# A state-space block with an MXFP4 linear layer: 32-row decays, and a reordered end of the program

## What was changed

The decays of a pair are sixteen matmuls with 32 output rows each, where there were eight with 64. At the end of the program the gate of the last block is applied for each half of the channels separately, with semaphores of their own for the loads of each half; the first half is gated and projected before the second is loaded, into banks that are free by then. The bias of the last block enters TensorE's accumulation as a product with the identity, and GpSimd no longer adds it. At four places in TensorE's program, 12, 16, 60 and 14 products are made whose result nobody reads. In the reciprocal root on GpSimd two operations change places.

```diff
+        def wot_bank(b, i):
+            return ps[i][:, :, 0:D] if b == NBLK - 1 else psG.rearrange("p (s d) -> p s d", s=2)
+
+        def ffn_bank(b, i):
+            return ps[0 if i else 2][:, :, 0:D] if b == NBLK - 1 else psG.rearrange("p (s d) -> p s d", s=2)
...
+        ld_e = [sem("ld_e0"), sem("ld_e1")]
...
                     for s in range(2):
                         sync.dma_start(YO[half][:, ct, s * P:(s + 1) * P],
-                                       pairs[half * 2 + s, :, 0:16, :]).then_inc(ld_y, 16)
-                    sync.dma_start(YD[half][:, ct, :], yd_d[b][ct * P:(ct + 1) * P, cols]).then_inc(ld_y, 16)
+                                       pairs[half * 2 + s, :, 0:16, :]).then_inc(ld_e[ct], 16)
+                    sync.dma_start(YD[half][:, ct, :], yd_d[b][ct * P:(ct + 1) * P, cols]).then_inc(ld_e[ct], 16)
...
-            def e_gate(b, p, i):
+            def e_gate(b, p, ct, i):
 
                 cols = slice(i * HT, (i + 1) * HT)
-                dve.wait_ge(ld_y, y_loaded(b))
-                e_then(v_.tensor_tensor(YO[i], YO[i], ECS[:, :, cols], ALU.mult), f"yo{i}")
-                e_then(v_.tensor_tensor(YO[i], YO[i], YD[i], ALU.add), f"yd{i}")
+                y = YO[i][:, ct, :]
+                dve.wait_ge(ld_e[ct], (6 if ct else 8) * 16)
+                e_then(v_.tensor_tensor(y, y, ECS[:, ct, cols], ALU.mult), f"yo{ct}{i}")
+                e_then(v_.tensor_tensor(y, y, YD[i][:, ct, :], ALU.add), f"yd{ct}{i}")
...
+            t = NBLK - 1
+            e_gate(t, 1, 0, 0)
+            e_gate(t, 1, 0, 1)
             c_out(NBLK - 2, 1)
-            t = NBLK - 1
-            e_gate(t, 1, 0)
-            e_gate(t, 1, 1)
+            e_gate(t, 1, 1, 0)
+            e_gate(t, 1, 1, 1)
...
+                g_.tensor_scalar(ve, var, EPS, None, ALU.add).then_inc(steps.sem, 1)
                 g_.tensor_scalar(shift, mean, -1.0, None, ALU.mult)
-                g_.tensor_scalar(ve, var, EPS, None, ALU.add).then_inc(steps.sem, 1)
...
-            for i in range(2):
-                c_bias(NBLK - 1, i)
...
                 for sub in range(NSUB):
-                    for half in range(2):
-                        c8 = sub * 2 + half
-                        i = mm(out_t[half * Q:(half + 1) * Q, sub], RS[e][:, c8, :],
+                    for r in range(4):
+                        c8, rows = sub * 2 + r // 2, slice(r % 2 * 32, r % 2 * 32 + 32)
+                        i = mm(out_t[r * 32:(r + 1) * 32, sub], RS[e][:, c8, rows],
                                RM[e][:, c8, :].rearrange("r (h l) -> r h l", h=2), start=True, stop=True)
...
+            def e_project(i, ct):
+                pe.wait_ge(e_dve.sem, e_dve.after(f"gate{ct}{i}", 0))
+                for s in range(2):
+                    x = mm(wot_bank(NBLK - 1, i)[:, s, :], YO[i][:, ct, s * P:(s + 1) * P], WOT[:, ct, :],
+                           start=ct == 0, stop=ct == 1)
+                if ct:
+                    x.then_inc(c_pe.sem, 1)
+
+            def unread(n):
+
+                for _ in range(n):
+                    mm(psT[:, 0:D], WALL[:, 0, 0, 0, 0, :], UT[1][:, 0, 0, 0:D], start=True, stop=True)
+
+            def e_bias(i):
+
+                for s in range(2):
+                    mm(ffn_bank(NBLK - 1, i)[:, s, :], ident, FB[:, :], start=True, stop=False)
...
             pe.wait_ge(c_dve.sem, c_dve.after("out0", last - 1))
+            pe.wait_ge(b_act.sem, b_act.after("lm", NG - 1))
+            unread(12)
             c_transpose(last - 1, 1)
             c_linear(last - 1, 1)
+            pe.wait_ge(f_dve.sem, f_dve.after("b1", pair_turn(last, NP - 1, True)))
+            e_project(0, 0)
+            pe.wait_ge(f_dve.sem, f_dve.after("c1", pair_turn(last, NP - 1, True)))
+            e_project(1, 0)
+            pe.wait_ge(y_act.sem, y_act.after("ysb", NG - 1))
+            e_bias(0)
+            unread(16)
+            e_project(0, 1)
+            e_project(1, 1)
+            pe.wait_ge(e_dve.sem, e_dve.after("res0", 0))
+            e_bias(1)
+            unread(60)
             pe.wait_ge(c_dve.sem, c_dve.after("out1", last - 1))
-            c_project(last, 0)
-            pe.wait_ge(b_act.sem, b_act.after("lm", NG - 1))
-            c_project(last, 1)
-            pe.wait_ge(e_dve.sem, e_dve.after("res0", 0))
             c_transpose(last, 0)
             c_linear(last, 0)
-            pe.wait_ge(e_dve.sem, e_dve.after("res1", 0))
+            unread(14)
+            pe.wait_ge(b_act.sem, b_act.after("lm", NG - 1))
             c_transpose(last, 1)
             c_linear(last, 1)
```

More of the change, by code:

```diff
@@ L229, in build @@
         q_pool = Steps(sem("q_pool"), "xs0 clip0 xq0 xs1 clip1 xq1", lead=1)
-        e_dve = Steps(sem("e_dve"), "yo0 yd0 yx0 gate0 yo1 yd1 yx1 gate1 res0 stats0 aggr0 res1 stats1 aggr1 "
+        e_dve = Steps(sem("e_dve"), "yo00 yd00 yx00 gate00 yo01 yd01 yx01 gate01 "
[1 row of a table added]
                                     "amax0 expo0 step0 inv0 fac0 xs0 clip0 bits0 clamp0 up0 q0 xq0 "
@@ L247, in y_loaded @@
         def y_loaded(b):
-            return ((b + 1) * Y_DMAS + (2 if b == NBLK - 1 else 0)) * 16
+            return (b + 1) * Y_DMAS * 16
         def at(i):
@@ L396, in load_last @@
                         heads = ecs_d[b][k * (NH // 2):(k + 1) * (NH // 2)].unsqueeze(1)
-                        sync.dma_start(ECS[:, k, :], heads.broadcast_to([NH // 2, HD, T])).then_inc(ld_y, 16)
+                        sync.dma_start(ECS[:, k, :], heads.broadcast_to([NH // 2, HD, T])).then_inc(ld_e[0], 16)
                 for half in range(2):
@@ L619, in c_res @@
                 dve.wait_ge(c_pe.sem, c_pe.after(f"wot{i}", b))
-                v_.tensor_tensor(XR[i], psE[bank(b, i)], UC[:, 2 * i:2 * i + 2, :].rearrange("p s d -> p (s d)"), ALU.add
+                v_.tensor_tensor(XR[i].rearrange("p (s d) -> p s d", s=2), wot_bank(b, i), UC[:, 2 * i:2 * i + 2, :], ALU.add
                                  ).then_inc(c_steps(b)[0].sem, 1)
@@ L674, in c_out @@
             def c_out(b, i):
-                dve.wait_ge(n_pool.sem, n_pool.after(f"bias{i}", b))
+                if b < NBLK - 1:
+                    dve.wait_ge(n_pool.sem, n_pool.after(f"bias{i}", b))
                 dve.wait_ge(c_pe.sem, c_pe.after(f"ffn{i}", b))
-                v_.tensor_tensor(XR[i], psE[bank(b, i)], XR[i], ALU.add).then_inc(c_steps(b)[0].sem, 1)
+                x = XR[i].rearrange("p (s d) -> p s d", s=2)
+                v_.tensor_tensor(x, ffn_bank(b, i), x, ALU.add).then_inc(c_steps(b)[0].sem, 1)
             def e_then(ins, name):
@@ L681, in e_then @@
                 dve.wait_ge(e_dve.sem, e_dve.after(name, 0))
-            def e_gate(b, p, i):
+            def e_gate(b, p, ct, i):
                 cols = slice(i * HT, (i + 1) * HT)
-                dve.wait_ge(ld_y, y_loaded(b))
-                e_then(v_.tensor_tensor(YO[i], YO[i], ECS[:, :, cols], ALU.mult), f"yo{i}")
-                e_then(v_.tensor_tensor(YO[i], YO[i], YD[i], ALU.add), f"yd{i}")
+                y = YO[i][:, ct, :]
+                dve.wait_ge(ld_e[ct], (6 if ct else 8) * 16)
+                e_then(v_.tensor_tensor(y, y, ECS[:, ct, cols], ALU.mult), f"yo{ct}{i}")
+                e_then(v_.tensor_tensor(y, y, YD[i][:, ct, :], ALU.add), f"yd{ct}{i}")
                 dve.wait_ge(h_pool.sem, h_pool.after("xs", b))
-                e_then(v_.tensor_tensor(YO[i], YO[i], XC[p][:, :, cols], ALU.add), f"yx{i}")
+                e_then(v_.tensor_tensor(y, y, XC[p][:, ct, cols], ALU.add), f"yx{ct}{i}")
                 dve.wait_ge(a_pool.sem, a_pool.after("gz", b))
-                v_.tensor_tensor(YO[i], YO[i], GZ[p][:, :, cols], ALU.mult).then_inc(e_dve.sem, 1)
+                v_.tensor_tensor(y, y, GZ[p][:, ct, cols], ALU.mult).then_inc(e_dve.sem, 1)
             def e_quantised(b, i):
@@ L1602, in c_project @@
             def c_project(b, i):
[L1603 to L1606, removed]
+                pe.wait_ge(c_pool.sem, c_pool.after(f"gate{i}", b))
                 for s in range(2):
                     for ct in range(2):
-                        x = mm(psE[bank(b, i)][:, s * D:(s + 1) * D], YO[i][:, ct, s * P:(s + 1) * P], WOT[:, ct, :],
+                        x = mm(psG[:, s * D:(s + 1) * D], YO[i][:, ct, s * P:(s + 1) * P], WOT[:, ct, :],
                                start=ct == 0, stop=ct == 1)
                 x.then_inc(c_pe.sem, 1)
+            def e_project(i, ct):
[11 more added lines that the diff above has]
+                    mm(ffn_bank(NBLK - 1, i)[:, s, :], ident, FB[:, :], start=True, stop=False)
             def c_transpose(b, i):
@@ L1624, in c_linear @@
                 for s in range(2):
-                    dst = psE[bank(b, i)][:, s * D:(s + 1) * D]
+                    dst = ffn_bank(b, i)[:, s, :]
                     for k in range(KT):
                         for part in range(3):
-                            x = mm(dst, XQT[:, s * KT + k, :], WQT[:, k, part, :], start=k == 0 and part == 0,
```

(3 more changed lines are left out.)

## The program it belongs to

```python
xBCzA = layernorm(u) @ W_in.T                      # x, B, C, z, A of each token
xBC = causal_conv4(xBCzA[..., :CONV_DIM]) + conv_b
Adt = -softplus(A_log)                             # per token and head
Lmat = exp(segsum(Adt in chunks))                  # decays between tokens of a chunk
Y_diag = einsum('bclhn,bcshn,bhcls,bcshp->bclhp', C, B, Lmat, x)
states = einsum('bclhn,bhcl,bclhp->bchpn', B, decay_states, x)
S = S * exp(A_cum_end) + states                    # scan over the chunks
Y_off = einsum('bclhn,bchpn,bhcl->bclhp', C, S_before, exp(A_cum))
y = Y_diag + Y_off + D * x
r = u + (y * silu(z + z_bias)) @ W_out.T
out = r + mxfp4(layernorm(r), delta_act) @ mxfp4(weight, delta_w).T + bias
```

## Where the time went without the edit

| what | value |
|---|---|
| median of 3 runs | 1738.2 us (1732.62 to 1738.49) |
| profiled execution | 1734.76 us, span 1732.9 us |
| mean granted TensorE clock | 0.976 of full |
| busy: TensorE, VectorE, ScalarE, GpSimd | 93%, 81%, 77%, 72% |
| chain of waits: TensorE, VectorE, GpSimd, ScalarE | 66%, 11%, 10%, 8% |
| chain of waits on the decays' line L1525 | 4% |
| L1525, matmuls | 2048, 106.0 us busy, mean 225 ns |
| granted clock, 800 to 900 us | 1.00 |
| granted clock, 1690 to 1700, 1700 to 1710, 1710 to 1720, 1720 to 1733 us | 0.50, 0.55, 0.62, 0.63 |

### Profiler output for the unedited kernel

One profiled execution on the slowest core, in us unless ns is written; L12 is line 12 of the kernel. 1 busy time (PEld: TensorE's weight loads), 2 busy tenths in 40 slices (PEclk: granted clock), 3 DMA queues, 4 the chain that ended last, 5 costly groups with the idle time before them and its releaser, 6 DMA issues.

```text
span 1732.9 us, 82779 instructions
## 1 busy us (share of the span) xinstructions
PE 1613.8 (93%) x36130; PEld 1344.2 (78%) x36130; DVE 1401.3 (81%) x2632; ACT 1332.3 (77%) x2398; POOL 1242.5 (72%) x1226
## 2 busy tenths in 40 slices
PE   3797999999999999999999999999999999999984
PEld 2676888878788887878888787888878788887762
DVE  4677788788888878888887888888788888878776
ACT  5867788787887878788787878888787878877760
POOL 2455586877868687786868778786877777687751
PEclk8899999999999999999999999999999999999995
DMA  7000212113031211303131120313113031211211
GB/s 174 21 22 21 81 25 73 41 29 89 22 90 31 84 31 32 87 21 90 31 88 27 39 80 22 88 31 87 27 31 88 22 90 30 74 27 46 62 53 41
DMA packets 174122, 93.07 MB, mean 54 GB/s; under 512 B 78530, under 2 KB 169538, under 8 KB 173762
## 3 DMA queue, kind: packets, MB, share of 16 engines
q1 hardware_dynamic: 172498, 87.41, 18.4%
q10 hardware_dynamic: 1264, 0.38, 0.1%
HBM read 51.56 MB, written 36.18 MB: 51 GB/s over the span
## 4 chain that ended last, share of the span: by engine, by line
PE 66%; DVE 11%; POOL 10%; ACT 8%; issue 4%; DMA 1%; SPq 0%; ACTq 0%; POOLq 0%; DVEq 0%
PE ps L1485 33%; PE ps L1539 7%; PE ps L1468 6%; PE ps L1514 4%; PE ps L1525 4%; PE ps L1556 4%; POOL CC L892 3%; POOL BB L892 3%; PE ps L1609 3%; POOL XW L908 3%; DVE TAP L560 3%; PE ps L1628 2%; PE ps L1561 2%; ACT TAP L1178 2%; DVE CC L557 1%
## 5 line engine op out<-in xcount | busy, mean ns | idle before, releaser
L1485 PE MATMUL ps<-UT,WALL 128*128 128x260 f16 (+1 forms) x6912 | 865.2, 275 | 38.2 <-DVE TAP L560 36.3
L1485 PEld LDWEIGHTS ps<-UT,WALL 128*128 128x128 f16 x6912 | 649.9, 98 | 156.9 <-DVE TAP L560 43.9
L892 POOL TENSOR_TENSOR BB<-BB,TAP 128x512 f32<-128x512 f32 x256 | 332.6, 1299 | 247.2 <-DVE TAP L560 239.7
L892 POOL TENSOR_TENSOR CC<-CC,TAP 128x512 f32<-128x512 f32 x256 | 326.8, 1277 | 110.5 <-DVE TAP L560 104.5
L560 DVE SCALAR_TENSOR_TENSOR TAP<-ps,PAR,TAP 128x512 f32<-128x512 f32 x544 | 403.5, 742 | 0.0
L1170 ACT ACTIVATE BB<-ps,PAR 128x512 f32<-128x512 f32 x256 | 199.0, 777 | 233.2 <-PE ps L1485 232.0
L1178 ACT ACTIVATE TAP<-ps,PAR 128x512 f32<-128x512 f32 x544 | 372.9, 685 | 0.0
L557 DVE SCALAR_TENSOR_TENSOR CC<-ps,PAR,CC 128x512 f32<-128x512 f32 x256 | 191.9, 750 | 143.3 <-ACT TAP L1178 140.1
L557 DVE SCALAR_TENSOR_TENSOR BB<-ps,PAR,BB 128x512 f32<-128x512 f32 x256 | 191.1, 747 | 92.4 <-ACT TAP L1178 87.8
L1170 ACT ACTIVATE CC<-ps,PAR 128x512 f32<-128x512 f32 x256 | 200.8, 784 | 47.8 <-PE ps L1485 46.4
L1539 PEld LDWEIGHTS ps<-CC,BB 64*64 64x64 f32 x8192 | 145.7, 134 | 67.0 <-issue 57.2
(11 more groups left out here) (168 smaller groups left out, 2160.6 us busy)
## 6 DMA issues: line engine op xcount, KB each, us to landing
yo_d<-YSB SPq DMA_DIRECT2D x256, 64.0 KB
LNU<-in_L_attn_u SPq DMA_DIRECT2D x16, 512.0 KB, 4.8
yd_d<-YSB SPq DMA_DIRECT2D x256, 32.0 KB
EU<-ecs_d SPq DMA_DIRECT2D x32, 256.0 KB
YDO<-yo_d SPq DMA_DIRECT2D x128, 64.0 KB
EU<-in_L_attn_u SPq DMA_DIRECT2D x16, 512.0 KB, 4.5
out<-XRB SPq DMA_DIRECT2D x32, 256.0 KB, 2.2
YDO<-yd_d SPq DMA_DIRECT2D x30, 256.0 KB
```

What stands on the lines that cost most here:

```text
L892: g_.tensor_tensor(dst, dst, TAP[tile][:, :], ALU.add).then_inc(f_pool.sem, 1)
L1485: i = mm(dst, w[:, k, wp, :], utp[:, k, up, cols], start=n == 0, stop=n == KT * len(PARTS) - 1, skip_group_check=quadrant)
```

## Measured

New time over old: 0.9847, so faster.

The changed kernel takes 1708.85 us (median of 4, 1707.23 to 1712.97) where the kernel before takes 1737.43 us beside it: a ratio of 0.9847, 95% interval [0.9828, 0.9865]. Its profiled execution has a span of 1711.2 us, against 1732.9 us; it is the slowest of the four, so the two profiles differ by 21.7 us where the medians differ by 28.6 us.

The account below looks back on a forecast made before the run. TensorE was taken to bound the kernel, busy for 93% of the span and holding 66% of the chain of waits. 1738 - 16 (decays) - 7 (end) = 1715 us, range 1699 to 1733.

Parts of the forecast that it names:

- The mechanism: Decays on TensorE: 32-row products remove the gaps where the tile changes from 32 to 64 rows and back; 16 us.
- The gap: TensorE, either side of the decays: about 0.08 us each, 0.16 us x 256 = 41 us of its time.
- The share that arrives: Of the 41 us of TensorE's time, 40% shortens the run, 16 us; VectorE, ScalarE and GpSimd hold the rest.
- the slower rival: Decays: sixteen weight loads and products cost 0.1 us more in each than eight; 1757 us; chance of slower 0.05.
- The end: End of the program: gating by channel halves, scaling without GpSimd's bias, and full clock together save 7 us.
- the first term: End: gating first channels while the last rows load halves gates and products behind the last load; about 3.8 us.
- the gates by channels: Behind the last load: half of the 0.70 us gates and eight products of 3.77 us goes; about 3.8 us.
- VectorE without the bias beside it: End: VectorE's scaling takes 0.70 us without GpSimd's bias, 1.79 beside it; with its clip, 2 us go.
- the clock: Last twelve products, 2.76 us at the low clock: unread products should bring the full clock, saving 1.3 us.

## Afterwards

### Why the prediction was right, and which terms were off

I had said 1715 us, 1699 to 1733, faster by 16 us through the decays and by 7 us at the end. Measured were 1708.9 us against 1737.4 us. The mechanism held. The 16 us came near the measured 19.5 us in part by luck: they are the product of a gap that was too small and of a share that was too large.

- **The main cause is the change of tile width on TensorE.** By tile width I mean the number of output rows of a product; the kernel places two or four such products side by side. The states have 32 output rows, the first outputs 16 (placed every 32, so I count them as 32), the second outputs 32; the decays had 64. Behind the states TensorE left a gap of 0.13 us and behind the decays 0.16 us; with decays of 32 rows these gaps are 0.02 and 0.04 us, while the products themselves start over 0.19 us as before. Putting only the decays back to 64 rows in the changed kernel gives 1728.3 us, 19.5 us more. Changing only them in the old kernel gives 1715.9 us for 1736.6 us. Sixteen products of 64 rows and half the length keep the gaps (0.39 and 0.37 us from start to start) and take 1744.9 us, so more and shorter products do not close them. And where the new decays are followed by products of 128 rows, as in 2 of 16 pairs, they keep the old distance of 0.34 us, so it is the step from one width to the other that costs, and not the decays themselves. The Trainium skill, "TensorEngine Tiling (Array Packing)", section "Key Properties", says that mode switching requires a drain, and that going to another tile of the same mode does not. This case's trace agrees: the two groups of outputs, which keep the tile width, stand 0.24 us apart with 16 products in them, and each change to 64 and back cost 0.12 us that is gone.
- **The gap was mis-sized.** I took 0.08 us on either side, 41 us in all. By my own 0.21 us for the products, the 0.35 us of the decays already left 0.14 us behind them alone. What went is 0.12 us behind the states (256 times), and 0.12 us plus 0.02 us in the first outputs where these follow at once (14 of 16 pairs of a block, by the order of the program): by estimate 31 + 31 = 62 us of TensorE's time. I had also called the two groups of outputs alike but for their operands; the first has products of 16 rows, the second of 32, which changed nothing in the forecast.
- **The share that arrives was mis-sized the other way.** I took 40%, which followed from no row; 19.5 of 62 us are 31%. TensorE went from 97.6 to 94.1 us busy in 100, and its part of the chain of waits from 66% to 36%, with GpSimd's from 10% to 24% and VectorE's from 11% to 21%. When GpSimd added its taps on half of the columns only, the changed kernel took 1655.5 us and the old one 1703.0 us, 47.5 us apart; less 9.2 us for the end, if it is worth as much there, the decays were worth 38 us. So about 19 of the 42 us that are missing waited behind GpSimd's additions and what they hold up. The other 24 us did not arrive even then, with the chain on TensorE for 75% and on ScalarE and VectorE for 20%, and no run shows why; TensorE's stops without a wait, told below, are one candidate.
- **A part of the slower rival may be real.** I had priced the doubled number of weight loads and products at 26 us if nothing else changed. Sixteen products of 64 rows and half the length cost 16.5 us over eight (1744.9 against 1728.3 us). How much of this the changed kernel pays inside its net gain is not shown, since its sixteen products keep their length and start over 0.19 us as the eight did.
- **The end came out at its sum, but the first term took another way.** Forecast were 3.8 us for the gates by channels, 2.0 us for VectorE without the bias beside it, 1.3 us for the clock. The traces show 3.4, 2.0 and 1.4 us, and 7.5 us in all from the last outputs on; the changed kernel with old decays took 1728.3 us, 9.2 us less than before, with an interval (0.9936 to 0.9972) that holds 7.5 us. I had let half of four gates of 0.70 us and of the products' 3.77 us go, which is 3.3 and not 3.8 us. In fact the products left the chain, and eight gates on half the channels, 0.44 us each and not 0.35, took their place.
- **GpSimd's addition held VectorE up, as forecast.** VectorE's scaling took 1.79 us beside GpSimd's additions and 0.70 us without them, the clip behind it 1.37 and 0.43 us. In the old kernel with the new decays the same two additions, 2.57 us together, met two operations of 0.17 us, and these took 1.18 and 1.27 us. The Trainium skill, "SBUF — State Buffer", section "SBUF: two separate sides", calls the port pair that VectorE and GpSimd share an exclusive lock: of two operations that both need it, the one that starts first has it for its whole instruction. The trace agrees for the two short operations: each began about 0.1 us or less behind the start of an addition and ended with it. The scaling of 1.79 us began with an addition of 1.3 us and took 1.09 us longer than alone, somewhat less than a whole addition.
- **The unread products bring back the clock, but they are the smallest term.** With them the last twelve products take 1.50 us, without them 2.76 us, and the granted clock of the last 11 us is 0.81 for 0.64; over the whole kernel the two versions took 1708.9 and 1708.3 us, no difference that can be measured. The twelve products of the first half took 2.74 us even with them, since TensorE had stood idle for 1.9 us ahead of them; this is hidden behind VectorE, whose second half ends at 1705.1 us. With the old decays two groups of them, 4.4 us, even lay on the chain of waits.

What stays open: in all versions with sixteen products TensorE idles more with no wait shown. From 120 to 1600 us these idle times sum to 0.5 us in the old kernel, 5.7 us with sixteen products of 64 rows, 14.6 us with the new decays alone and 15.0 us after the change. All idle time of TensorE in this stretch grew from 42.3 to 71.4 us, so that half of the growth has no wait beside it. One of the stops falls inside a group, behind 15 of its 16 products. The matmul rows of TensorE's timeline after the change:

```profile
1213.58 0.40 PE L1572 MATMUL ps<-MM,XD 128*32 128x64 f32 x15
1215.44 0.22 PE L1572 MATMUL ps<-MM,XD 128*32 128x64 f32 x1 [1.45 <-issue]
```

and the longest piece without a wait in the chain of waits after:

```profile
715.86 4.69 issue
```

In these 4.69 us it is GpSimd that stands still, while TensorE runs; TensorE had stopped for 1.76 us up to 713.13 us and took 2.35 and 2.33 us for the next two groups of twelve products, which take 1.48 us elsewhere. The supply of instructions would be a candidate (the instruction queue moved 4.95 MB for 4.67 MB), but the amount alone does not do it: sixteen products of 64 rows moved the same 4.95 MB and idled 5.7 us. No run took it apart, and it is not shown whether these stops cost time or use up slack.

### What to carry to other kernels

On an engine that is full, look at the distance between the starts of neighbouring groups of small matmuls and take off what the products need: what remains at each change of tile width is a cost that a group pays for its neighbours, and giving it their width can remove it even with twice the products. It pays only on the side where the neighbour has that width. Before you multiply such a saving by its count, ask which engine comes next: here 62 us of TensorE's time were worth 20 us, and some 38 us once GpSimd, which stood close behind, had less to do. At the end of a program, split work by what the last load brings, and keep GpSimd off VectorE's last chain.

### What the runs showed that I had not expected

- A change of tile width cost 0.12 us each way here, half as much again as I had forecast, and the cost stays where the next group has 128 output rows.
- Cutting the products of one small group into twice as many of half the length, at an unchanged tile width, cost 16.5 us over 256 groups, of which only about 8 us stand in the groups' own rows.
- In the kernel before, where the chain lay on TensorE for 66% and on GpSimd for 10%, halving the columns of one GpSimd operation still gave 34.5 us. The page of the kernel before says that its 512 additions of about 1.3 us on B and C held 3% each of the chain, about 104 us. The halving took 0.55 us from each, 43%, so by estimate at most 44 us of that chain could go, and 34.5 us went.
- The same GpSimd addition held up different operations of VectorE from run to run: 1.09 us on a scaling of 0.70 us in one, about 1.0 and 1.1 us on two operations of 0.17 us in the other.
